# A recurrent layer with a mixture of experts on one core: another order of the pass, and an end inside the same block

## The diff under test

In the passes, the queues of all five engines get another order. SyncE spreads the values ahead of the expert weights. GpSimd gathers an expert's four blocks in one go, with the scatters grouped. VectorE issues the read of a column after the hidden step, takes the mixes and the own term at other columns, and in the first pass runs columns 1 to 3 ahead of the first hidden step. ScalarE, not VectorE, multiplies the rows by their second normalisation. One step (`own`) goes to the other PSUM bank. The shared expert's part is added on TensorE into the sums that first fill the table, and the end moves into the first block, in eight pieces, with the last addition on VectorE.

```diff
                     if p + 1 < NSEG:
                         spread_v(p + 1)          # SyncE: was after load_expert(e0 + 1)
+                    ...
+                for c in range(NSEG):
+                    sp.dma_start(m_all[:, c], view(moe_sum[:, :])[c]).then_inc(fin_loaded[c], 16)
+                for c in range(NSEG):
+                    sp.wait_ge(fin_ready, c + 1)
+                    sp.dma_start(view(out)[c], m_all[:, c]).then_inc(out_stored, 16)
...
 # GpSimd
                     if p >= 2:
                         kv(p, 7)
-                        scatter(e0 - 2, 3)
+                    if p + 2 < NSEG:
+                        diff(p + 2)
                     gather(e0 + 2, 0, 1, 2, 3)
                     if p >= 2:
-                        scatter(e0 - 1, 0, 1)
-                    gather(e0 + 3, 0)
...
+                        scatter(e0 - 1, 0, 1, 2, 3)
+                    gather(e0 + 3, 0, 1, 2, 3)
                     if c < NSEG:
                         kv(c, 0)
                         kv(c, 1)
                         kv(c, 2)
                     rms_pow(p - 1)
                     if c < NSEG:
+                        kv(c, 3)
                         kv(c, 4)
+                    scatter(e0, 0, 1)
                     if c < NSEG:
                         kv(c, 5)
+                    scatter(e0, 2, 3)
...
 # VectorE
-                        scan(p, i)
+                        ahead = p == 1 and 1 <= i < NRS
+                        if not ahead:
+                            scan(p, i)
                         if i == 0:
                             sum_o(p - 1)
+                        if n == 0:
+                            for j in range(1, NRS):
+                                column(p, j - 1)
+                                scan(p, j)
+                        if i == 1:
+                            if p + 2 < NSEG:
+                                mixes(p + 2, MIX_V)
+                            if not ahead:
+                                column(p, i)
                         if i == 3:
                             normalise(p - 1)
-                        r_state(p, i)
-                        if c < NSEG:
-                            carry(c, i)
                         if n:
                             hid_step(*prev(n))
                         if f == 1 and e:
                             scale_y(e - 1)
+                        if i == 4:
+                            residual(p - 1)          # was at i == 5, after weigh_own
+                        if i == 7 and c < NSEG:
+                            own(c)
+                        if n == 0:
+                            column(p, NRS - 1)
+                        elif i != 1 and not ahead:
+                            column(p, i)
...
-                            rms(p - 1)
...
-                            mixes(p + 2, *{4: (MIX_V, MIX_R), 6: (MIX_K,), 7: (MIX_W, MIX_G)}.get(i, ()))
+                            mixes(p + 2, *{3: (MIX_R, MIX_K), 5: (MIX_W,), 6: (MIX_G,)}.get(i, ()))
...
 # VectorE, end
+                for c in range(NSEG + 1):
+                    if c < NSEG:
+                        v.wait_ge(act_ready, c + 1)
+                        V.tensor_tensor(s_all[:, c], s_all[:, c], silu_all[:, c], ALU.mult).then_inc(prod_ready, 1)
+                    if c:
+                        v.wait_ge(prod_ready, c)
+                        V.tensor_tensor(m_all[:, c - 1], x_all[:, c - 1], s_all[:, c - 1],
+                                        ALU.add).then_inc(fin_ready, 1)
 # ScalarE
+                def rms(c):
+                    after(act, mpow_ready, c + 1)
+                    for b in range(NB):
+                        ins = A.activation(h2[:, b, :], x2[:, b, :], ACT.Copy, scale=ms[:, 2, b:b + 1])
+                    ins.then_inc(h2_ready, 1)
...
+                        if i == (4 if tail else 5):
+                            rms(p - 1)
 # TensorE, the sums that first fill the table
+                    X.matmul(pY[:, :], ident[:, :], xnT[:, c, :], start=True, stop=False)
                     for b in range(NB):
                         ins = X.matmul(pY[:, b * P:(b + 1) * P], selscore[:, b * P:(b + 1) * P], down_b[:, c, :],
-                                       start=True, stop=True)
+                                       start=False, stop=(b == NB - 1))
...
 # TensorE, a pass
+                        if i == 4 and not tail:
+                            add_o(p, 0)              # was after expert_step
                         if n:
                             expert_step(e, f)
...
-                        if i == 3 and going:
-                            proj("A", MIX_W, c, (taken["K"], c + 1))
+                        if i == 3:
+                            w_out(fin, (taken["K"], c + 1) if going else (taken["VAR"], p))
                         if i == 4 and going:
-                            lora_out(c, (taken["R"], c + 1))
-                        if i == (3 if tail else 4):
-                            w_out(fin, (taken["A"], c + 1) if going else (taken["VAR"], p))
+                            proj("A", MIX_W, c, (taken["WO"], p))
                         if i == 5 and going:
-                            own(c)
-                            proj("G", MIX_G, c, (taken["WO"], p))
+                            lora_out(c, (taken["R"], c + 1))
+                            proj("G", MIX_G, c, (taken["A"], c + 1))
+                        if i == 6 and going:
+                            own(c)
...
-        with nc.Block() as block:                # the second block, with an addition and a product on
-            ...                                  # VectorE, silu on ScalarE, the last addition on GpSimd
```

More of the change, by code:

```diff
@@ L252, in build @@
         taken = {n: sem(f"{n}_taken") for n in names}
-        BANK = {"V": 0, "FO": 0, "R": 0, "B": 0, "C": 0, "H2": 0, "VAR": 1, "K": 1, "A": 1, "WO": 1, "G": 1}
+        BANK = {"V": 0, "FO": 0, "R": 0, "B": 0, "H2": 0, "VAR": 1, "K": 1, "WO": 1, "A": 1, "G": 1, "C": 1}
         F_BANK = (0, 1, 0, 1)
@@ L313, in build @@
         x_again = sem("x_again")
+        fin_loaded = [sem(f"fin_loaded{c}") for c in range(NSEG)]
+        act_ready = sem("act_ready")
+        prod_ready = sem("prod_ready")
+        fin_ready = sem("fin_ready")
+        out_stored = sem("out_stored")
+        silu_all = xnT[:, :, :].rearrange("p s (b c) -> p s b c", b=NB)
+        s_all = hT[:, :, 0:SEG].rearrange("p s (b c) -> p s b c", b=NB)
+        x_all = xa[:, :, 0:D].rearrange("p (s b) c -> p s b c", b=NB)
+        m_all = moe.rearrange("p (s b) c -> p s b c", b=NB)
         NSTEP = E * NF
@@ L382, in _ @@
                     e0 = 2 * (p - 1)
+                    if p + 1 < NSEG:
+                        spread_v(p + 1)
                     if p >= 2:
                         load_expert(e0 + 1)
-                    if p + 1 < NSEG:
-                        spread_v(p + 1)
                     if p >= 2:
@@ L391, in _ @@
                 reload_x(NSEG - 1)
-                sp.wait_ge(x_again, 16 * NSEG)
+                sp.wait_ge(kv_ready, DK * NSEG)
+                sp.wait_ge(dram_written, 16 * NB * E)
+                view = lambda t: t.rearrange("(s b p) c -> s p b c", p=P, b=NB)
+                for c in range(NSEG):
[3 more added lines that the diff above has]
+                    sp.dma_start(view(out)[c], m_all[:, c]).then_inc(out_stored, 16)
+                sp.wait_ge(out_stored, 16 * NSEG)
             @block.gpsimd
@@ L513, in _ @@
                         kv(c, 1)
-                    gather(e0 + 3, 2, 3)
-                    if c < NSEG:
                         kv(c, 2)
-                        kv(c, 3)
                     rms_pow(p - 1)
                     if c < NSEG:
+                        kv(c, 3)
                         kv(c, 4)
+                    scatter(e0, 0, 1)
+                    if c < NSEG:
                         kv(c, 5)
-                    scatter(e0, 0)
+                    scatter(e0, 2, 3)
                     if c < NSEG:
                         kv(c, 6)
-                    scatter(e0, 1, 2)
-                scatter(E - 4, 3)
                 scatter(E - 3, 0, 1, 2, 3)
@@ L530, in _ @@
                 scatter(E - 1, 0, 1, 2, 3)
-                pool.wait_ge(dram_written, 16 * NB * E)
             @block.vector
@@ L568, in carry, with column @@
                         V.tensor_copy(kvS[:, i, 0:1], kvS[:, i, SEG:SEG + 1]).then_inc(carried, 1)
+                def column(c, i):
+                    r_state(c, i)
+                    if c + 1 < NSEG:
+                        carry(c + 1, i)
                 def sum_o(c):
@@ L607, in residual @@
                     V.tensor_scalar(ms[:, 1, :], ms[:, 0, :], 1.0 / D, EPS_RMS, ALU.mult, ALU.add).then_inc(mse_ready, 1)
[L609 to L613, removed]
                 def block_out(c):
@@ L831, in _ @@
                     if j == 6:
-                        own(0)
                         mixes(1, MIX_V)
```

(72 more changed lines are left out.)

## The computation

```python
xn = layernorm(x)
# s: recurrent attention (16 heads of 8) with group norm and gate, then a GELU feed-forward
h = rms_norm(xn); xx = shift(h) - h
r, k, v = ((h + xx * mu) @ W for each)        # W of 128x128
g = silu((h + xx*mu_g) @ Wg)
dt = exp(-exp(w0 + tanh((h + xx*mu_w) @ wA) @ wB))
# per step: o = r.(S + u*kv);  S = dt*S + kv
o = group_norm(o) * g
x1 = xn + o @ Wo
s = x1 + gelu(rms_norm(x1) @ ffn_w1) @ ffn_w2
# m: 16 experts, each picks its best 512 tokens by score
eo = (silu(xin @ gw + gb) * (xin @ up_w + up_b)) @ down_w + down_b
m = scatter_add(eo * score) + shared_expert(xn)
out = x + s * silu(m)
```

## The kernel as it stood

| | before |
|---|---|
| median of 3 runs | 594.36 us (593.31 to 595.61) |
| profiled execution's own time | 592.56 us |
| its span | 590.7 us |
| TensorE (PE) busy | 444.3 us, 75% |
| VectorE (DVE) busy | 439.8 us, 74% |
| GpSimd (POOL) busy | 366.4 us, 62% |
| ScalarE (ACT) busy | 248.1 us, 42% |
| mean granted TensorE clock | 0.914 of full speed |

### Its profile

One profiled execution on the slowest core, in us unless ns is written; L12 is line 12 of the kernel. 1 busy time (PEld: TensorE's weight loads), 2 busy tenths in 40 slices (PEclk: granted clock), 3 DMA queues, 4 the chain that ended last, 5 costly groups with the idle time before them and its releaser, 6 DMA issues. The chain is left out here.

```text
span 590.7 us, 6236 instructions
## 1 busy us (share of the span) xinstructions
PE 444.3 (75%) x2090; PEld 261.7 (44%) x2090; DVE 439.8 (74%) x759; ACT 248.1 (42%) x364; POOL 366.4 (62%) x261
## 2 busy tenths in 40 slices
PE   1878787775758699869879977987987987999200
PEld 0453354544623446527435553743544555565100
DVE  7497999989849986996897799689778668143046
ACT  4483533221226356444535644453563551545011
POOL 4951833530086887697687879769768874244425
PEclk9977999997869999989989997998999899999755
DMA  8207660001447127614822931571492242232254
GB/s 220 63 1 163 176 143 1 0 2 36 138 135 172 64 29 181 152 13 116 173 65 37 216 104 15 145 176 31 87 188 81 29 105 73 49 72 19 18 143 142
DMA packets 46657, 55.70 MB, mean 94 GB/s; under 512 B 4705, under 2 KB 38945, under 8 KB 45601
## 3 DMA queue, kind: packets, MB, share of 16 engines
q1 hardware_dynamic: 35360, 46.37, 29.4%
q0 software_dynamic: 11264, 8.92, 10.9%
HBM read 42.43 MB, written 12.85 MB: 94 GB/s over the span
## 5 line engine op out<-in xcount | busy, mean ns | idle before, releaser
L431 POOL DMA_INDIRECT moe_sum<-y,idx x64 | 123.1, 1924 | 49.4 <-DVE y L739 35.2
L410 POOL TENSOR_TENSOR state<-state,k_sb 128x512 f32<-128x512 f32 x64 | 95.2, 1506 | 26.8 <-issue 26.7
L551 DVE TENSOR_TENSOR_SCAN state<-dec,state 128x512 f32<-128x512 f32 x64 | 109.5, 1710 | 0.6 <-issue 0.6
L1000 ACT ACTIVATE second<-pG,ex_bias 128x512 f32<-128x512 f32 x64 | 44.1, 690 | 91.4 <-PE pU L1297 91.3
L732 DVE SCALAR_TENSOR_TENSOR second<-pU,ex_bias,second 128x512 f32<-128x512 f32 x64 | 48.0, 749 | 45.8 <-PE pY L1306 28.4
L1296 PE MATMUL pG<-second 128*128 128x512 f32 x128 | 71.2, 640 | 2.1 <-DVE second L732 2.0
L1297 PE MATMUL pU<-second 128*128 128x512 f32 x128 | 69.6, 627 | 0.0
L1306 PE MATMUL pY<-second 128*128 128x128 f32 x512 | 60.5, 276 | 12.0 <-DVE second L732 12.0
L1306 PEld LDWEIGHTS pY<-second 128*128 128x128 f32 x512 | 59.0, 192 | 22.2 <-DVE second L732 18.6
L560 DVE TENSOR_TENSOR rs<-r,state 128x512 f32<-128x512 f32 x64 | 53.6, 838 | 8.1 <-PE pO L1150 7.1
L422 POOL DMA_INDIRECT second<-row_table,idx x32 | 33.9, 1058 | 41.2 <-DVE idx L723 32.6
(11 more groups left out here) (166 smaller groups left out, 786.1 us busy)
## 6 DMA issues: line engine op xcount, KB each, us to landing
state<-v_dram SPq DMA_DIRECT2D x8, 2048.0 KB, 12.8
second<-in_ex_gu SPq DMA_DIRECT2D x16, 512.0 KB, 3.5
second<-in_ex_dn SPq DMA_DIRECT2D x16, 256.0 KB, 4.1
row_table<-xa SPq DMA_DIRECT2D x8, 288.0 KB, 8.7
state<-in_x SPq DMA_DIRECT2D x4, 512.0 KB, 5.8
v_dram<-v_sb SPq DMA_DIRECT2D x8, 256.0 KB
moe_sum<-y SPq DMA_DIRECT2D x8, 256.0 KB, 2.3
xa<-in_x SPq DMA_DIRECT2D x8, 256.0 KB, 13.2
```

The costliest lines, as they stand in the source:

```text
L410: G.tensor_tensor(kvS[:, i, 1:SEG + 1], vb[:, VPOS[i], :], k_sb, ALU.mult).then_inc(kv_ready, 1)
L431: G.indirect_dma_start(moe_sum[:, :], bass.IndirectOffsetOnAxis(ap=idx[:, e * NB + q:e * NB + q + 1], axis=0), y[:, e % 2, q, :], None, co ...
L551: V.tensor_tensor_scan(kvS[:, i, 1:SEG + 1], dec[c % 2], kvS[:, i, 1:SEG + 1], kvS[:, i, 0:1], ALU.mult, ALU.add).then_inc(scan_done, 1)
L1000: A.activation(sg[:, f % 2, :], pG[f % 2][:, :], ACT.Silu, bias=ex_bias[:, 0, e * NF + f:e * NF + f + 1]).then_inc(sg_ready, 1)
```

## On the chip

New time over old: 0.9553, so faster.

The changed kernel takes 567.97 us (median of 4 runs, 565.76 to 570.13) beside 594.65 us before (median of 4): a ratio of 0.9553, 95% interval 0.9501 to 0.9604, or 26.7 us less.

What follows compares the result with a forecast made beforehand. No engine was held to be full; each pass was a ring of hand-overs through in-order queues. The sum 594.4 - 15 - 5 - 12 + 4 gave about 566 us, set to 570, range 558 to 585.

Steps and rivals of the forecast that it cites:

- Six like passes give 15 us: Passes between 190 and 490 us: earlier rows and values' transfer end two recurring waits, 2.5 us a pass, 15 in all.
- that half: In the passes: spreading the values ahead of weight loads ends GpSimd's wait of 24.3 us in six passes.
- The other half: In the passes: second normalised rows move from VectorE to ScalarE, ending TensorE's wait of 25.8 us in six passes.
- The first pass gives 5 us: First pass: three columns of scan and product fill VectorE's idle 8.05 us; 5 us should reach the end.
- The end gives 12 us: After the last scatter: load starts 4 us earlier, and load to end falls from 26.4 to 18 us; 12 us gained.
- The identity products delay the list by 4 us: Bias sums during list building: eight identity products, about 1 us each, outlast VectorE's one-hots and cost some 4 us.
- The 4 us by which the forecast was set above its own sum: Whole kernel: 570 us taken instead of about 566, since orders of queues seldom pay in full.

## Review

### Why the prediction was right

The kernel took 567.97 us where 570 was forecast, and the main cause is what the sum said it was, two halves of like size: with the new end alone in the old passes the kernel took 583.21 us (594.15 for the kernel before beside it), so the end gave 10.9 us net and the new order of the passes 15.2.

*Six like passes give 15 us, since TensorE's wait for the second rows and GpSimd's for the spread values fall away.* The size was right: the six passes take 275.45 us instead of 291.30, 15.9 less, and both waits are gone from the trace (25.8 and 24.3 us in six passes to none and 1.7). The granted TensorE clock in these passes was 0.96 before and 0.98 after; TensorE's busy time there fell by 2.0 us (252.24 to 250.20), so the clock is at most a small part. The reasons were half right. With the transfer of the values put back behind the weights the time rose by 7.0 us, so that half stands.

The other half failed in its reason. The prediction held that VectorE issues the rows late, behind scans and mixes, and that ScalarE would make them early. With their product back on VectorE and all else kept, the time rose by only 2.8 us, and the product then started as late in a pass as before, 34.8 us after the pass's square (ScalarE's squaring of the centred output) against 35.0, a mean of five passes. What was late lay further up the chain (TensorE's output projection, residual, squares, GpSimd's power, product). In the kernel before, VectorE came to the product only 1.26 us after the power's end (303.19):

```profile
301.24 1.95 POOL L415 TENSOR_TENSOR ms<-ms,minus_half 128x4 f32<-128x4 f32 x1 [0.66 <-DVE ms L607]
...
304.45 1.76 DVE L612 TENSOR_TENSOR gl<-x,ms 128x512 f32<-128x512 f32 x1
```

In the new order TensorE's projection starts 15.4 us after the square instead of 25.9, VectorE takes the residual at 19.4 instead of 27.2, and the power ends at 26.1 instead of 33.8. With the product on VectorE and the residual put back one column later, behind the column's read, the passes' gain was gone: 588.09 us, 20.1 more than the changed kernel. So the early residual is needed. But 20.1 is more than the whole new order gave, since TensorE waited 20.3 us in six passes for a PSUM bank (a buffer for its products) that the new order asks for a step earlier than the old; what an early residual is worth alone isn't shown. VectorE's order of the column's read and the hidden step is worth nothing alone (567.70 us with it put back). The prices don't add, and how the rest of the 15.2 divides among TensorE's and GpSimd's new orders stays open.

*The first pass gives 5 us, since three columns run in VectorE's idle 8.05 us.* This step failed. The first pass took 47.98 us instead of 46.52. The columns run ahead as meant, but behind them stands a mix for segment 3 that needs GpSimd's difference (the shifted tokens minus the tokens), and GpSimd makes it after eight gathers and five products. VectorE stood 8.39 us there, with the hidden step behind the mix. With that one mix moved two columns later the first pass took 45.41 us, yet the whole 567.09 us, which can't be told from 567.97.

*The end gives 12 us.* It gave 14.4: 33.1 us from the last scatter's issue to the end before, 18.7 with the new end. In the changed kernel's trace the start of the load, without the second block, comes 4.9 us earlier (4 in the sum), and the part from the load to the end is 9.4 shorter (8.4 in the sum). VectorE's product takes 0.69 us there instead of a median of 1.57, because GpSimd no longer adds beside it; before, too, the one product that ran ahead of GpSimd's first addition took 0.69.

*The identity products delay the list by 4 us.* With the new end alone the list's first gather came 3.4 us later and the first pass's square 4.7 (172.83 to 177.57); over the seven traces with these products the square came 3.3 to 6.8 us later. The mechanism held: a sum comes every 2.77 us instead of 1.91. ScalarE doesn't pace it alone, as the prediction had it: of each 2.77 us it waits 2.17 for TensorE's products (1.31 of 1.91 before), and the two take turns on one PSUM buffer.

So the closeness is partly luck. The sum had 28 us (15 + 5 + 12 - 4). Its terms as the traces show them give 24.1 (15.9 - 1.5 + 14.4 - 4.7): the end and the passes made up 3.3 of what the first pass and the identity products lost, and the other 2.6 up to the measured 26.7 lie between single traces and medians. The 4 us by which the forecast was set above its own sum had no term behind them; the measured time lies some 2 us from either.

### What to carry to other kernels

A wait that recurs once a pass shows where to look and not what its going is worth: GpSimd's wait of 24.3 us in six passes came to 7.0 when its remedy was taken back. The remedy has to be read along the whole chain behind the wait. Here the last link, the product, was worth 2.8 us at most, and its move didn't decide the gain. Before idle time is filled, look at what will stand next in the same queue: a step with a new dependence there kept the hole (8.05 us became 8.39) and only renamed it. A last stage that passes each piece through several engines gained 14.4 us here when it was cut to the engine that paces it, in the same block, with the engine that disturbed it taken out.

### What the runs showed of the hardware

VectorE's short operations can be held for a whole burst of GpSimd's work. In the kernel after, one of the squares (128x128, a median of 0.28 us) took 3.38 us beside three products on GpSimd:

```profile
295.68 3.73 POOL L428 TENSOR_TENSOR state<-state,k_sb 128x512 f32<-128x512 f32 x3
296.19 3.38 DVE L621 CUSTOM_DVE_ANT_0 gl<-x 128x128 f32<-128x128 f32 x1
```

It ended at 299.57, just after GpSimd's third product (299.41): held over all that was left of the burst, not slowed by a share. The form of the kernel with the rows' product on VectorE shows the same (3.39 us beside 3.72 of GpSimd's).

The Trainium skill's page "SBUF — State Buffer", under "Who interferes with whom", calls the port pair that the two engines share an exclusive lock, held for a whole instruction. The trace agrees that it blocks and doesn't divide, and shows more, since the wait lasted through several instructions of GpSimd's.

Which of VectorE's operations pays depends on where it stands. The read of a column took a mean of 838 ns before and 1082 in the kernel after, and the scan 1710 and 1384. With only the read put back ahead of the hidden step the read took 765 ns and the scan 1611, and the kernel's time did not change.
